# Masked graph attention: scores masked and exponentiated in transposed form, with masks turned by DMA and by TensorE

**Profile.** The page is one execution under the profiler, slowest core; times in us unless marked ns, Lnnn a source line. Parts: engine busy times, 40 slices in busy tenths (PEclk is TensorE's granted clock), DMA queues, the critical chain, the costliest instruction groups (busy, mean ns, idle before and its releaser), DMA issues.

```text
span 838.7 us, 20232 instructions
## 1 busy us (share of the span) xinstructions
PE 787.7 (94%) x5956; PEld 751.1 (90%) x5956; DVE 709.8 (85%) x1944; ACT 521.0 (62%) x1081; POOL 586.5 (70%) x769
## 2 busy tenths in 40 slices
PE   5899999999989999799998999989999899999994
PEld 3699999999979999799997899979998899999994
DVE  4688998999969898598986999779896898989895
ACT  4666666666646756466665666556665566675663
POOL 2767677686856868468694786947768577686853
PEclk9999999999999999999999999999999899999998
DMA  5112334244152532424333343323424135243413
GB/s 188 64 63 92 124 126 156 86 145 159 65 177 67 171 125 98 142 87 151 125 104 136 118 137 109 131 109 125 164 75 170 70 125 176 77 163 139 158 46 101
DMA packets 54312, 101.56 MB, mean 121 GB/s; under 512 B 5072, under 2 KB 37840, under 8 KB 54224
## 3 DMA queue, kind: packets, MB, share of 16 engines
q1 hardware_dynamic: 52496, 100.68, 34.9%
q10 hardware_dynamic: 1728, 0.01, 0.1%
HBM read 83.89 MB, written 16.78 MB: 120 GB/s over the span
## 4 chain that ended last, share of the span: by engine, by line
POOL 48%; issue 32%; PE 8%; DVE 7%; ACT 2%; POOLq 2%; DMA 1%; ACTq 0%; SPq 0%; DVEq 0%
POOL mask L357 14%; POOL y L376 12%; POOL y L382 8%; POOL ax_lo L371 7%; POOL x_hi L364 5%; PE ps_o L845 3%; PE ps_scores L825 2%; POOL x_lo L366 2%; DVE pT_lo L577 1%; DVE probs L588 1%; PE ps_pT L795 1%; DVE probs L595 1%; ACT slope L430 1%; DVE low L604 1%; POOLq L271 1%
## 5 line engine op out<-in xcount | busy, mean ns | idle before, releaser
L845 PE MATMUL ps_o<-x_hi,pT_hi 128*128 128x256 f32 x1024 | 301.3, 294 | 0.7 <-issue 0.7
L845 PE MATMUL ps_o<-x_hi,pT_lo 128*128 128x256 f32 x1024 | 290.8, 284 | 0.0
L845 PE MATMUL ps_o<-x_lo,pT_hi 128*128 128x256 f32 x1024 | 290.7, 284 | 0.0
L441 ACT ACTIVATE probs<-probs,low 128x1024 f32<-128x1024 f32 x128 | 147.6, 1153 | 207.6 <-DVE low L604 192.3
L371 POOL TENSOR_TENSOR ax_lo<-ax,ax_hi 128x256 fp32r<-128x256 f32 x128 | 94.1, 735 | 216.1 <-ACT ax_hi L447 215.2
L845 PEld LDWEIGHTS ps_o<-x_hi,pT_hi 128*128 128x128 f32 x1024 | 197.2, 193 | 1.9 <-issue 1.3
L845 PEld LDWEIGHTS ps_o<-x_lo,pT_hi 128*128 128x128 f32 x1024 | 197.3, 193 | 0.0
L845 PEld LDWEIGHTS ps_o<-x_hi,pT_lo 128*128 128x128 f32 x1024 | 196.7, 192 | 0.0
L614 DVE SCALAR_TENSOR_TENSOR scores<-ps_scores,neg_c,slope 128x384 f32<-128x384 f32 (+2 forms) x176 | 113.7, 654 | 78.4 <-ACT slope L430 78.0
L577 DVE TENSOR_TENSOR pT_lo<-ps_pT,pT_hi 128x512 fp32r<-128x512 f32 x256 | 165.7, 678 | 0.8 <-ACT pT_hi L420 0.8
L420 ACT ACTIVATE pT_hi<-ps_pT 128x512 fp32r<-128x512 f32 x256 | 139.1, 602 | 32.7 <-PE ps_o L845 13.5
(11 more groups left out here) (71 smaller groups left out, 1111.7 us busy)
## 6 DMA issues: line engine op xcount, KB each, us to landing
adj_rows<-in_adj_dram SPq DMA_DIRECT2D x128, 512.0 KB, 4.7
x_rows<-in_x_dram SPq DMA_DIRECT2D x64, 256.0 KB, 2.8
out_dram<-y SPq DMA_DIRECT2D x15, 1024.0 KB, 8.4
out_dram<-y SPq DMA_DIRECT2D x1, 768.0 KB, 3.7
out_dram<-y SPq DMA_DIRECT2D x1, 256.0 KB, 3.7
a_cols<-in_L_gnn_a_rel_dram ACTq DMA_DIRECT2D x2, 2.5 KB, 4.2
w_col<-in_L_gnn_time_w_dram ACTq DMA_DIRECT2D x1, 0.2 KB, 4.5
t_cols<-in_L_gnn_t_rel_dram ACTq DMA_DIRECT2D x1, 1.2 KB, 5.4
```

The source lines that it names most:

```text
L441: act.activation(probs[:, q % 2, :], probs[:, q % 2, :], ACT.Exp, bias=low[:, q % PAIR:q % PAIR + 1], scale=-1.0, accum_out=sums[:, q % PA ...
L845: last = pe.matmul(ps_o[:], left[:, q % 2, c, :], right[:, half, c, :], start=(c == 0 and m == 0), stop=(c == TILES - 1 and m == 2))
```

**Old kernel.**

- time, median of 3 runs: 840.2 us (839.41 to 842.15)
- span of the profiled execution: 838.7 us
- PE busy: 787.7 us, 94%
- PEld (weight loads) busy: 751.1 us, 90%
- DVE busy: 709.8 us, 85%
- POOL busy: 586.5 us, 70%
- ACT busy: 521.0 us, 62%
- DVE, masking of stored blocks (L588): 128.7 us, mean 1006 ns
- DVE, scores stored (L614): 113.7 us
- DVE, ax and low halves of x (L623, L624): 50.1 and 50.0 us
- DVE, low halves of the probabilities (L577): 165.7 us, 678 ns for 128x512
- ACT, exponential (L441) and high halves (L420): 147.6 and 139.1 us
- POOL, ax_lo (L371): 94.1 us
- DMA: 101.56 MB, mean 121 GB/s
- PE busy from 100 to 300 us: 194.45 us, granted clock 0.99

**Computes.**

```python
e_struct = jnp.einsum('bid,bjd,rd->bijr', hidden, hidden, a_rel)
tenc = jnp.cos(A_interval[..., None] * time_w)          # A_interval is adj
e_time = jnp.einsum('bijt,rt->bijr', tenc, t_rel)
e = jax.nn.leaky_relu(e_struct + e_time, negative_slope=0.2)
sel = take_along_axis(e, clip(adj - 1, 0, 4)[..., None], axis=-1)[..., 0]
alpha = where((adj >= 1) & (adj <= 5), sel, -9.0e15)
alpha = softmax(alpha, axis=-1)
x = layernorm(x + einsum('bij,bjd->bid', alpha, hidden), eps=1e-5)
```

**Modification.** The softmax works on transposed blocks. For column block c, the stored blocks (c and below) are already the transposed ones; their masks are made in bfloat16 by GpSimd and turned by a DMA transpose from SBUF to SBUF. The blocks above it are transposed by TensorE into PSUM, and a bfloat16 matmul of the unturned mask with an identity adds the mask onto each of them there; ScalarE takes the exponential straight from PSUM. The probabilities are then in the form in which the product with x needs them, so their transposes are left out. Rows' sums come from a column of ones beside x in the product. One maximum for a whole batch stands in for each row's own. Leaky ReLU is made from a Relu with scale 4 on ScalarE and a scaled sum with a running maximum on VectorE. Blocks of x are loaded a second time for the transposes of x, which go in pairs; ScalarE and VectorE make the halves of x and of x times a. The output is stored in halves of a batch.

```diff
+LOADED = 16
+PREP = 14
+SCORES = 12
+ROWS_LOADED = 10
+ADJ_LOADED = 6
+SPLIT = 6
+CONVERTED = 3
+TURNED = 2
...
+BITS_SLOTS = 4
+MASK_SLOTS = 2
...
-        ps_sT = psum("ps_sT", [P, N])
-        ps_pT = psum("ps_pT", [P, TILES, P])
-        ps_o = psum("ps_o", [P, D])
-        ps_x = psum("ps_x", [P, DC, P])
+        ps_sT = psum("ps_sT", [P, TILES, P])
+        ps_o = psum("ps_o", [P, 2, BANK])
+        ps_x = psum("ps_x", [P, DC, 2, P])
+        ps_small = psum("ps_small", [P, BANK])
...
+            def turn_mask(k, loop):
+                until_all(sp, loop, (bits_ready, k + 1, PAIR), (masked_ready, k - MASK_SLOTS + 1, PAIR))
+                sp.wait_ge(ident_ready, 1)
+                c = k % TILES
+                sp.dma_start_transpose(maskT[:, k % MASK_SLOTS, c:TILES, :], bits[:, k % BITS_SLOTS, c * P:N]).then_inc(mask_turned[k % MASK_SLOTS], 16)
...
-            def make_mask(j, loop):
-                until_all(pool, loop, (adj_loaded[j % ADJ_SLOTS], 16 * (j // ADJ_SLOTS + 1), 16 * PAIR // ADJ_SLOTS), (low_ready, j - 1, PAIR))
-                pool.tensor_scalar(mask[:, j % 2, :], adj_rows[:, j % ADJ_SLOTS, :], -1.0, -MASKED, ALU.add, ALU.mult).then_inc(mask_ready, 1)
+            def convert(j, loop):
+                until_all(pool, loop, (adj_loaded[j % ADJ_SLOTS], 16 * (j // ADJ_SLOTS + 1), 16 * PAIR // ADJ_SLOTS),
+                          (mask_turned[(j - BITS_SLOTS) % MASK_SLOTS], 16 * ((j - BITS_SLOTS) // MASK_SLOTS + 1), 16 * PAIR // MASK_SLOTS),
+                          (sT_ready, (j - BITS_SLOTS) // TILES * (TILES - 1) + (j - BITS_SLOTS) % TILES, 2 * (TILES - 1)))
+                pool.tensor_scalar(bits[:, j % BITS_SLOTS, :], adj_rows[:, j % ADJ_SLOTS, :], -1.0, MASKED, ALU.add, ALU.mult).then_inc(bits_ready, 1)
...
-            def copy_pT(q, loop):
-                for h in range(HALVES):
-                    until(act, pT_ready, 2 * q + h + 1, loop, 2 * PAIR)
-                    if h == 0:
-                        until(act, o_ready, q - 1, loop, PAIR)
-                    act.activation(pT_hi[:, q % 2, h * PER:(h + 1) * PER, :], ps_pT[:, h * PER:(h + 1) * PER, :],
-                                   ACT.Copy).then_inc(pT_hi_ready, 1)
...
+            def raise_pT(q, loop):
+                until(act, probs_ready, q + 1, loop, PAIR)
+                until(act, o_ready, q - 1, loop, PAIR)
+                act.activation(pT_hi[:, q % 2, :, :], probs[:, q % 2, :, :], ACT.Copy).then_inc(pT_hi_ready, 1)
...
+            def raise_xT(g, loop):
+                half, c = g // TILES % 2, g % TILES
+                until(act, xT_ready, g // 2 + 1, loop, PAIR // 2)
+                until(act, group_multiplied, (g // TILES - 1) * GROUPS + GROUPS_TO_ROW[c + 1], loop, 2 * GROUPS)
+                act.activation(xT_hi[:, half, :, c * P:(c + 2) * P], ps_x[:].rearrange("p k t i -> p k (t i)"), ACT.Copy)
+                for d in range(DC):
+                    last = act.activation(ax_hi[:, c:c + 2, d, :], ps_x[:, d, :, :], ACT.Copy, scale=a_cols[:, d, 0:1])
+                last.then_inc(ax_hi_ready, 1)
...
-            def exponentials(q, loop):
-                until(act, low_ready, q + 1, loop, PAIR)
-                act.activation(probs[:, q % 2, :], probs[:, q % 2, :], ACT.Exp, bias=low[:, q % PAIR:q % PAIR + 1],
-                               scale=-1.0, accum_out=sums[:, q % PAIR:q % PAIR + 1]).then_inc(probs_ready, 1)
...
+            def exponentials(q, loop):
+                half, c = q // TILES % 2, q % TILES
+                until(act, neg_max_ready, q // TILES + 1, loop, 2)
+                if c > 0:
+                    until(act, pT_lo_ready, q - 1, loop, PAIR)
+                    until(act, sT_ready, q // TILES * (TILES - 1) + c, loop, 2 * (TILES - 1))
+                    act.activation(probs[:, q % 2, 0:c, :], ps_sT[:, 0:c, :], ACT.Exp, bias=neg_max[:, half:half + 1], scale=1.0)
+                until(act, masked_ready, q + 1, loop, PAIR)
+                act.activation(probs[:, q % 2, c:TILES, :], probs[:, q % 2, c:TILES, :], ACT.Exp, bias=neg_max[:, half:half + 1],
+                               scale=1.0).then_inc(probs_ready, 1)
...
+            def steep_scores(s, loop):
+                batch, half = s // TILES, s // TILES % 2
+                for k, (row, column, count) in enumerate(SETS[s % TILES]):
+                    n = batch * GROUPS + GROUPS_BEFORE[s % TILES] + k
                     until(act, group_multiplied, n + 1, loop, 2 * GROUPS)
-                    until(act, group_stored, n - 1, loop, 2 * GROUPS)
-                    act.activation(slope[:, n % 2, 0:width], ps_scores[:, n % 2, 0:width], ACT.Identity,
-                                   bias=neg_c[:, 1:2], scale=SLOPE).then_inc(slope_ready, 1)
-            def copy_xT(g, loop):
-                until(act, xT_ready, g + 1, loop, PAIR)
-                until(act, group_multiplied, (g // TILES - 1) * GROUPS, loop, 2 * GROUPS)
...
+            def mask_scores(q, loop):
+                c, half = q % TILES, q // TILES % 2
+                until_all(dve, loop, (mask_turned[q % MASK_SLOTS], 16 * (q // MASK_SLOTS + 1), 16 * PAIR // MASK_SLOTS),
+                          (group_stored, (q // TILES + 1) * GROUPS, 2 * GROUPS), (pT_lo_ready, q - 1, PAIR))
+                dve.tensor_tensor(probs[:, q % 2, c:TILES, :], blocks_of_column(half, c), maskT[:, q % MASK_SLOTS, c:TILES, :],
+                                  ALU.add).then_inc(masked_ready, 1)
...
-            def lower_pT(q, h, loop):
-                c = slice(h * PER, (h + 1) * PER)
-                until(dve, pT_hi_ready, 2 * q + h + 1, loop, 2 * PAIR)
-                dve.tensor_tensor(pT_lo[:, q % 2, c, :], ps_pT[:, c, :], pT_hi[:, q % 2, c, :].bitcast(F32),
...
+            def lower_pT(q, loop):
+                until(dve, pT_hi_ready, q + 1, loop, PAIR)
+                dve.tensor_tensor(pT_lo[:, q % 2, :, :], probs[:, q % 2, :, :], pT_hi[:, q % 2, :, :].bitcast(F32),
                                   ALU.subtract).then_inc(pT_lo_ready, 1)
...
-                first = dve.tensor_tensor_reduce(out=probs[:, q % 2, 0:split], in0=own, in1=mask[:, q % 2, 0:split],
-                                                 scale=1.0, scalar=3.0e38, op0=ALU.add, op1=ALU.min,
-                                                 accum_out=lows[:, slot, 0:1] if t < TILES - 1 else low[:, slot:slot + 1])
-                dve.tensor_tensor_reduce(out=probs[:, q % 2, split:N], in0=ps_sT[:, split:N], in1=mask[:, q % 2, split:N],
-                                         scale=1.0, scalar=3.0e38, op0=ALU.add, op1=ALU.min,
-                                         accum_out=lows[:, slot, 1:2]).then_inc(masked_part, 1)
-                dve.tensor_tensor(low[:, slot:slot + 1], lows[:, slot, 0:1], lows[:, slot, 1:2], ALU.min).then_inc(low_ready, 1)
...
+            def lower_xT(g, loop):
+                half, c = g // TILES % 2, g % TILES
+                until(dve, ax_hi_ready, g // 2 + 1, loop, PAIR // 2)
+                dve.tensor_tensor(xT_lo[:, half, :, c * P:(c + 2) * P], ps_x[:].rearrange("p k t i -> p k (t i)"),
+                                  xT_hi[:, half, :, c * P:(c + 2) * P].bitcast(F32), ALU.subtract)
+                for d in range(DC):
+                    last = dve.scalar_tensor_tensor(out=ax_lo[:, c:c + 2, d, :], in0=ps_x[:, d, :, :], scalar=a_cols[:, d, 0:1],
+                                                    in1=ax_hi[:, c:c + 2, d, :].bitcast(F32), op0=ALU.mult, op1=ALU.subtract)
+                last.then_inc(ax_lo_ready, 1)
...
+            def leaky_scores(s, loop):
+                batch, half = s // TILES, s // TILES % 2
+                for k, (row, column, count) in enumerate(SETS[s % TILES]):
+                    place = GROUPS_BEFORE[s % TILES] + k
+                    n = batch * GROUPS + place
+                    until_all(dve, loop, (steep_ready, n + 1, 2 * GROUPS))
+                    blocks = blocks_of_row(half, row, column, count)
+                    dve.tensor_tensor_reduce(out=blocks, in0=ps_scores[:, n % 2, 0:count * P].rearrange("p (c i) -> p c i", i=P),
+                                             in1=blocks, scale=SLOPE, scalar=-3.0e38, op0=ALU.add, op1=ALU.max,
+                                             accum_out=maxes[:, half, place:place + 1]).then_inc(group_stored, 1)
...
+            def column_maximum(n, loop):
+                until(dve, group_stored, (n + 1) * GROUPS, loop, 2 * GROUPS)
+                dve.tensor_reduce(column_max[:], maxes[:, n % 2, :], AX_X, ALU.max).then_inc(column_max_ready, 1)
+                until(dve, column_max_ready, n + 1, loop, 2)
+                dve.tensor_scalar(spread_max[:], ones[:], column_max[:, 0:1], None, ALU.mult).then_inc(spread_ready, 1)
+            def batch_maximum(n, loop):
+                until(dve, max_turned, n + 1, loop, 2)
+                dve.tensor_reduce(neg_max[:, n % 2:n % 2 + 1], ps_small[:, 0:P], AX_X, ALU.max, negate=True).then_inc(neg_max_ready, 1)
...
```

(191 more changed lines are left out.)

240 lines of the change are left out of this document (96 added, 144 removed).

**After the run.** Slower: a run takes 10.2% more time than it did.

The changed kernel takes 927.27 us (median of 4 runs, 925.07 to 928.55) where the one before takes 840.99 us. The ratio is 1.102, 95% interval 1.0998 to 1.1043. The profiled execution spans 923.3 us, against 838.7 us.

What follows compares the result with a forecast made beforehand. TensorE (near 705 us, 5.5 us a step) and VectorE (about 680 us, 5.3) were taken as balanced bounds; some 5.6 us a step over 128 steps, with 50 us of start and end, gave about 765 us, range 725 to 845.

Steps and rivals of the forecast that it cites:

- The step that failed: From TensorE at 5.5 us and VectorE at 5.3 us busy to some 5.6 us a step, occasional mutual waits included.
- low halves: On VectorE, the subtraction for the low halves, now reading both operands from SBUF: 177 us, where it was 166.
- 705 us busy: TensorE's busy time after losing the probability transposes and gaining mask matmuls and wider products: near 705 us, from 787.7.
- The mask matmul beside a transpose: On TensorE, a bfloat16 matmul added beside each of 448 score transposes: 0.06 to 0.12 us each, 27 to 54 us.
- the eight transposes that went: On TensorE, the probabilities' transposes removed from each step: 0.96 us at the matmul pitch, 122 us in all.
- VectorE was put at 680 us: VectorE's total after the change: about 680 us, from 709.8 us before.
- masking: On VectorE, the masking that is left once masking out of PSUM goes: near 120 us.
- the leaky step: On VectorE, its work for the leaky ReLU: near 120 us.
- the x splits: On VectorE, splitting x into halves: near 96 us.
- what the forecast took off and added on VectorE: VectorE loses joined minima (62 us) and masking out of PSUM (76 us); low halves go from 166 to 177 us.
- ScalarE was put at 575 us: ScalarE's total after the change: it rises to about 575 us.
- The rival that the prediction named: One mask DMA transpose holds its queue over 7 us, every step waits: about 950 us; slower by over 0.3% had 0.17.

**Why the prediction was wrong.**

The forecast was 765 us, with a range of 725 to 845, and faster at 0.80. The kernel became 86.3 us slower (840.99 to 927.27 us).

**The main cause is a constant beside the named operations.** The change also lets GpSimd split x into halves six row blocks ahead instead of eight. The last split of a batch then finishes about 5 us after TensorE wants it, 15 times, and each time TensorE's clock is at half when the work goes on. With the lead of eight put back alone, the changed kernel took 847.26 us: 80.0 of the 86.3 us were gone. With the lead of six put into the kernel before, and nothing else of the change, that one went from about 841 to 959.18 us. A lead of seven was not tried.

**The step that failed** was the one from busy sums to a step time: TensorE at 5.5 us and VectorE at 5.3 us a step "are balanced and wait for each other at times: some 5.6 us". It took each engine's queue as ready whenever the engine is. It did not follow when the last low half of x of a batch is made against when the product needs it, though the constant stood in the diff. The transposes on TensorE are really gone, but that time is idle time now: 178.1 us where it was 51.0.

**The same step failed a second time.** With the stops removed, the kernel was still no faster than before (847 against 841 us), though TensorE was busy for 61.9 us less. The row sums now come out of the product, so the reciprocal of a block's row sums comes a step later than before, and on VectorE it is queued behind the low halves of the next block. ScalarE's scaling waits for the reciprocal (154.2 us in all, where it never did), ScalarE's next scores are queued behind the scaling, and VectorE then waits for those scores, 148.6 us in all. Merely putting the scores ahead of the scaling on ScalarE, with the lead of eight kept, gave 798.51 us. With TensorE's transposes also released after the first exponential it took 781.08 us, inside the forecast range. The release alone had given only 1.4 us (845.84 us), as the VectorE and ScalarE loop still set the step.

**The terms of the sum.** TensorE was forecast at 705 us busy; it was 745.2 us, and 709.3 us in the version with all three edits. Most of these 35.9 us is the clock: matmuls were busy at half clock for 75.5 us and for 16.2 us, and half of the difference is an estimate of 29.7 us. The mask matmul beside a transpose was put at 0.06 to 0.12 us; the trace has a transpose and its mask matmul start every 0.17 us, where a transpose alone took about 0.11 (eight in 1.04 us, the last one's 0.28 us taken off), so about 0.06 us was added. By the same spacing the eight transposes that went were worth some 111 us, not the 122 us forecast. VectorE was put at 680 us and was 626.6. Its named parts were close: low halves 177 us forecast and 182.9 measured, masking 120 and 108.8, the leaky step 120 and 106.3, the x splits 96 and 98.9. But what the forecast took off and added on VectorE turns 709.8 us into about 580, not 680, and the 626.6 us hold small work that it did not name, such as the batch maximum (12.9 us) and the kernel's test of its sums and maxima (29.9 us). ScalarE was put at 575 us and was 522.7.

**The rival that the prediction named did not occur.** It was that the mask transposes by DMA hold their queue for over 7 us. They landed in 2.9 us (median, 6.4 us at most), their issue occupied the queue's engine for 1.2 us (median, 2.1 us at most), VectorE waited for them for 2.2 us in all, and turning only one block in each, instead of one to eight, left 927.23 us. In the 781.08 us version VectorE's wait for them is 13.0 us. The Trainium skill, "Advanced Engine Details and Errata", section "X-Bar Transpose (TRN2)", says that transposing DMAs are as fast as ordinary ones. The landing times here, 2.9 us for 32 to 256 KB turned beside 3.2 us for 256 KB loads of x, do not contradict it, but the sizes and paths differ, and no run here measured the rate.

**The clock.** Between the changed kernel and the one with the lead restored, the time at half clock fell by 100.2 us, from 143.5 to 43.3 us, and the matmuls' busy time by 19.4 us. The Trainium skill, "TensorE: Matmul & The Clock Gate", section "Terms", prices throttled time at itself times the share of pulses withheld, so 100.2 us at half clock would be an estimated 50 us. The trace gives less, because part of the low time is the stop itself, in which no matmul runs: matmuls were busy for 75.5 us at half clock with the short lead and for 29.7 us with the long one. Over that difference of 45.8 us the rule gives an estimated 22.9 us, near the 19.4 us. Not all the low time belongs to the late splits: in five batches TensorE had just stood for 3.4 to 4.9 us for the exponential, behind a pause of VectorE of 3.6 to 5.2 us before its masking that the profile puts down to no other engine. With the lead restored both pauses are still there five times, so they are no part of the 80.0 us.

Open: how much the second load of x and the longer start cost was not tried (the first product with x starts at 54.8 us, where it was 44.9); nor was a version without any DMA transpose.

**What to carry to other kernels.**

When a change shifts how far ahead each engine works, write down for every piece in which step it is made and in which it is needed, above all for the last piece of a batch; a lead that is too short costs its full lateness once a batch, and TensorE's half clock behind it. When engines run fixed orders, look for round trips (A waits for B, B's next piece is queued behind one that waits for A): their idle time is no slack, and moving one piece ahead of another can be worth more than the work that was removed. When an edit only moves a wait to another place, follow the chain to the loop that stays the same, and cut that.

**What was not expected of the hardware.**

A stop of 5.2 us was followed by some 4 us of work at the lower clock: the granted clock was 0.76 and 0.55 in two stretches of 5 us from the stop on, 1.00 on either side. Fifteen such stops go with 143.5 us at half clock where the changed kernel has 43.3 us without them, and sixteen with 145.0 us where the kernel before has 28.6 us.

VectorE's 128x1024 subtraction from SBUF takes anything from 1.2 to 2.05 us within one batch, 1429 ns in the mean. All 55 of the 128 that ran while GpSimd was idle took 1.21 or 1.22 us; the longer ones all overlap work of GpSimd, though some that overlap it took 1.21 us too. As no run separated the two engines, the cause is open.
